# First phase entered with one batch ready, last normalisations of batch 0 in the last phase, end of batch 1 by token halves

**Trace summary.** The page is one execution under the profiler, slowest core; times in us unless marked ns, Lnnn a source line. Parts: engine busy times, 40 slices in busy tenths (PEclk is TensorE's granted clock), DMA queues, the critical chain, the costliest instruction groups (busy, mean ns, idle before and its releaser), DMA issues.

```text
span 1687.6 us, 30746 instructions
## 1 busy us (share of the span) xinstructions
PE 1291.9 (77%) x10906; PEld 985.1 (58%) x10906; DVE 1267.9 (75%) x2483; ACT 967.2 (57%) x1749; POOL 443.2 (26%) x640
## 2 busy tenths in 40 slices
PE   3477888888787788787788788888777878877872
PEld 2145666666665666665656656657656656655651
DVE  6579769769769869768868858868957967966834
ACT  5166557557557557557556656656746656655621
POOL 5221321322313312302402402412312222233215
PEclk9589789789799899889889989979969979968985
DMA  2333303303303203212122221121230230320000
GB/s 63 95 65 88 65 1 67 65 1 88 65 3 66 48 19 73 49 32 61 25 48 47 52 56 37 32 65 23 65 66 7 62 65 1 87 61 1 3 27 25
DMA packets 62323, 78.93 MB, mean 47 GB/s; under 512 B 10232, under 2 KB 49160, under 8 KB 57292
## 3 DMA queue, kind: packets, MB, share of 16 engines
q1 hardware_dynamic: 62160, 76.79, 20.6%
HBM read 11.36 MB, written 2.10 MB: 8 GB/s over the span
## 4 chain that ended last, share of the span: by engine, by line
PE 47%; DVE 29%; issue 9%; ACT 8%; DMA 4%; POOL 2%; SPq 1%; DVEq 0%; ACTq 0%; POOLq 0%
DVE plo L1428 10%; PE sums L753 9%; DVE mx L1409 6%; PE s L860 6%; PE s L736 5%; PE s L717 5%; PE work L870 5%; PE sums L747 3%; DMA km<-xn 3%; ACT probs L994 2%; PE work L634 2%; PE work L818 2%; DVE stats L1288 2%; PE work L804 2%; PE work L832 2%
## 5 line engine op out<-in xcount | busy, mean ns | idle before, releaser
L994 ACT ACTIVATE probs<-s 128x512 f32<-128x512 f32 (+1 forms) x768 | 437.0, 575 | 378.5 <-PE s L736 366.6
L1428 DVE TENSOR_TENSOR plo<-probs 128x512 bf16<-128x512 f32 (+1 forms) x768 | 547.7, 729 | 112.8 <-ACT probs L994 87.4
L1409 DVE TENSOR_REDUCE mx<-s 128x1 f32<-128x512 f32 (+3 forms) x600 | 346.7, 593 | 153.3 <-PE s L717 147.5
L736 PE MATMUL s<-qs,ks 128*128 128x128 f16 (+4 forms) x1584 | 310.9, 284 | 56.7 <-ACT probs L994 35.2
L717 PE MATMUL s<-km,xq 68*128 68x128 f16 (+5 forms) x1584 | 231.7, 253 | 92.3 <-DVE mx L1409 68.5
L753 PE MATMUL sums<-probs,vbh 128*96 128x128 bf16 (+4 forms) x2208 | 288.2, 247 | 4.9 <-DVE plo L1428 2.7
L753 PE MATMUL sums<-plo,vbh 128*96 128x128 bf16 (+4 forms) x2208 | 281.8, 245 | 0.0
L717 PEld LDWEIGHTS s<-km,xq 68*128 68x128 f16 x1584 | 123.8, 118 | 200.4 <-DVE mx L1409 112.8
L753 PEld LDWEIGHTS sums<-probs,vbh 128*96 128x96 bf16 x2208 | 206.1, 136 | 46.9 <-issue 23.7
L753 PEld LDWEIGHTS sums<-plo,vbh 128*96 128x96 bf16 x2208 | 198.7, 136 | 2.1
L736 PEld LDWEIGHTS s<-qs,ks 128*128 128x128 f16 x1584 | 134.9, 105 | 102.3 <-ACT probs L994 57.8
(11 more groups left out here) (128 smaller groups left out, 1916.3 us busy)
## 6 DMA issues: line engine op xcount, KB each, us to landing
ks<-hid SPq DMA_DIRECT2D x96, 256.0 KB, 4.3
xq<-hid SPq DMA_DIRECT2D x48, 256.0 KB, 3.9
ks<-k4lo SPq DMA_DIRECT2D x48, 256.0 KB, 3.7
qs<-q_hl SPq DMA_DIRECT2D x144, 64.0 KB, 2.9
km<-xn SPq DMA_DIRECT2D x24, 128.0 KB, 4.9
w_sb<-in_w SPq DMA_DIRECT2D x12, 256.0 KB, 3.6
rows_sb<-in_rows SPq DMA_DIRECT2D x6, 256.0 KB, 3.7
h<-in_x SPq DMA_DIRECT2D x2, 512.0 KB, 4.3
```

The lines of the kernel that those rows point to most:

```text
L736: mm = pe.matmul(dst if f == 0 else packed(dst, f, 5), ks[:, u, f, :, :].rearrange("p i j -> p (i j)"), rhs, start=True, stop=True)
L994: act.activation(probs[:, ph.buffer(n), 0:used], s2[:, c % 2, 0:used], ACT.Exp, scale=SCALE).then_inc(S.p_ready, 1)
L1409: ins = dve.tensor_reduce(mx[:, s, g:g + k], s1[:, c % 2, at:at + k * n].rearrange("p (k n) -> p k n", n=n), AX_X, ALU.max)
L1428: dve.tensor_tensor(plo[:, ph.buffer(n), 0:used], w, high, ALU.subtract).then_inc(S.lo_ready, 1)
```

**Timings so far.**

- time, median of 3 runs: 1694.08 us (1689.36 to 1694.49)
- time of the profiled execution: 1689.44 us
- its span: 1687.6 us
- PE, DVE, ACT, POOL busy share: 77%, 75%, 57%, 26%
- 42 to 85 us (first phase): PE, DVE, ACT, POOL busy us, granted clock: 21.18, 23.25, 6.45, 8.64, 0.54
- 1580 to 1600 us, the same: 14.94, 19.04, 12.01, 7.48, 0.91
- 1640 to 1660 us, the same: 1.77, 11.03, 3.88, 13.31, 0.56
- 1660 to 1688 us, the same: 8.47, 9.65, 6.70, 14.20, 0.62

**Computes.**

```python
x = x + 0.5 * ffn(layernorm(x))          # x: (2, 1024, 128) f32
x = x + attn(layernorm(x))               # 6 post-norm layers, then ln(h, lnf_g, lnf_b)
x = x + 0.5 * ffn(layernorm(x))

def ffn(x):                              # w: 128x128, rounded to 4-bit levels
    return x @ w + bias + (x @ a) @ b
def attn(x):
    h = x + pos_encoding
    for each layer:                      # 16 heads of 8, hidden width 512
        scores = (q @ k.T) * scale * smask   # smask[i, j] = (i & j) == 0
        h = ln(h + softmax(scores) @ v @ wo + bo, g1, b1)
        h = ln(h + gelu(h @ w1 + b1_) @ w2 + b2_, g2, b2)
    return ln(h, lnf_g, lnf_b)
```

**Change tried.** The prologue's common wait is replaced by waits of single engines. TensorE enters the first phase when `ln_ht0` and `constants` are there. The position add of batch 1 (`ln_h1`) goes from POOL to DVE, its transposes and their copy go into the first phase, and two copies of extra key rows (`ks`) go from DVE to POOL. SyncE issues the layer's weights ahead of the store of `x1`. ScalarE does batch 1's first normalisation ahead of its constants. In the last phase DVE does the last statistics and the final normalisation of batch 0 between its two turns of batch 1; the last transposes of the last layer are left out. In the epilogue DVE does the affine step, and batch 1 goes by halves of four tiles, with three stores instead of two.

```diff
             for k in range(2):
-                uses[TURN[k, g]].append((f"t{k + 1}", g))
+                if nxt or k == 0:
+                    uses[TURN[k, g]].append((f"t{k + 1}", g))
...
@@ SyncE, in run()
                 if nxt is not None:
                     attn_weights(nxt, nl)
+                if prev is None:
+                    after(sp, "x1b_0")
+                    after(sp, "x1b_1")
+                    sp.dma_start(x1d, x1.rearrange("p t d -> p (t d)")).then_inc(x1_out, 16)
+                    after(sp, "zero_xq")
...
@@ TensorE
             half_ffn("in")
-            for b in range(B):
-                turn_tokens("ln", b, h[:, b * TB:(b + 1) * TB, :], f"ln_h{b}")
+            turn_tokens("ln", 0, h[:, 0:TB, :], "ln_h0")
+            after(pe, "constants")
+            after(pe, "ln_ht0")
...
+                if cur == 0 and tb is None:
+                    after(pe, "ln_ht1")
+                    after(pe, "constants_g")
...
+                    if prev is None and i == at(AT_PROJECT) + 4:
+                        turn_tokens("ln", 1, h[:, TB:, :], "ln_h1")
...
-            all_ready(pe)
             phases(pe, run)
-            half_ffn("out")
+            def last_ffn(dst, tokens, ready, step):
+                after(pe, ready)
+                for t in range(len(tokens)):
+                    mm = pe.matmul(dst[:, t * P:(t + 1) * P], ht[:, tokens[t] * P:][:, 0:P], weff[:], start=True, stop=True)
+                did(mm, step)
+
+            turn_tokens("out", 0, xn1, "out_xn0")
+            last_ffn(sums, range(TB), "out_ht0", "out_f0")
+            for g in range(2):
+                after(pe, f"out_xn1{g}")
+                for i in range(4):
+                    last = pe.transpose(s2[:, g, i * P:(i + 1) * P], xn[:, 4 * g + i, :], ident_sb[:])
+                did(last, f"out_t1{g}")
+                last_ffn(work[:, g, :], range(TB + 4 * g, TB + 4 * g + 4), f"out_ht1{g}", f"out_f1{g}")
...
@@ ScalarE
+            norm_1("in")
             act.wait_ge(tables_in, 16 * 13)
-            after(act, "zeros")
             act.copy(ident_h[:], ident_sb[:])
             act.copy(mask7[:], mask7_f)
+            turned_1("in")
+            after(act, "zeros")
             for s in range(SETS):
                 act.copy(vbh[:, s, :, 64:96], head_block.unsqueeze(1).to_broadcast([P, G, 32]))
-            norm_1("in")
-            turned_1("in")
-            extra_keys(0)
             for b in range(B):
 
                 after(act, f"in_h{b}")
                 did(act.copy(x1[:, b * TB:(b + 1) * TB, :], h[:, b * TB:(b + 1) * TB, :]), f"x1_{b}")
+            extra_keys(0)
             did(extra_keys(1), "constants")
             norm_1("ln")
-            turned_1("ln")
...
                             permute_keys()
+                            if prev is None:
+                                turned_1("ln")
...
-            all_ready(act)
             phases(act, run)
-            norm_1("fin")
-            norm_1("out")
-            turned_1("out")
+            def norm_last(name):
+                after(act, f"{name}_rstd11")
+                for t in range(4, TB):
+                    ins = act.activation(xn[:, t, :], h[:, TB + t, :], ACT.Identity,
+                                         bias=minus_mean[:, 1, t:t + 1], scale=rstd[:, 1, t:t + 1])
+                did(ins, f"{name}_xn11")
+
+            norm_last("fin")
+            after(act, "out_t0")
+            did(act.copy(ht[:, 0:T], s1[:].rearrange("p g n -> p (g n)")), "out_ht0")
+            norm_last("out")
+            for g in range(2):
+                after(act, f"out_t1{g}")
+                did(act.copy(ht[:, T + g * BANK:][:, 0:BANK], s2[:, g, :]), f"out_ht1{g}")
...
@@ GpSimd
-            after(pool, "ln_xn1")
-            did(pool.tensor_tensor(h[:, TB:, :], xn1, hid[:, 0, :]..., ALU.add), "ln_h1")
...
+            for i in (2, 3):
+                ins = pool.tensor_copy(ks[96:P, i, :, :, :].rearrange("p g i j -> p g (i j)"),
+                                       kext[96:P, :].unsqueeze(1).to_broadcast([32, G, P]))
...
+                        if cur is None and i == MLP_AT + 1:
+                            after(pool, "fin_mv0")
+                            did(rsqrt(0, means=False), "fin_rstd0")
...
+            after(pool, "out_mv0")
+            did(rsqrt(0, means=False), "out_rstd0")
+            for g in range(2):
+                last_rstd("fin", g)
+            last_bias(slice(0, TB), "out_xn0", "out_bias0")
+            for g in range(2):
+                last_rstd("out", g)
+            for g in range(2):
+                last_bias(slice(TB + 4 * g, TB + 4 * g + 4), f"out_xn1{g}", f"out_bias1{g}")
...
@@ VectorE
-            for i in (2, 3):
-                ins = dve.tensor_copy(ks[96:P, i, :, :, :]..., kext[96:P, :]...)
-            did(ins, "constants_v")
+            after(dve, "ln_xn1")
+            after(dve, "x1_1")
+            did(dve.tensor_tensor(h[:, TB:, :], xn1, hid[:, 0, :]..., ALU.add), "ln_h1")
...
+                    if cur is None and nxt is None:
+                        if i == MLP_AT + 1:
+                            dve.wait_ge(Z.h_ready, 1)
+                            did(tile_stats(0), "fin_mv0")
+                        if i == MLP_AT + 4:
+                            after(dve, "fin_rstd0")
+                            done(norm_tiles(xn1, 0, range(TB)))
+                            scale_and_add(xn1, 0, range(TB), "fin_h0")
+                            did(tile_stats(0), "out_mv0")
...
+            for g in range(2):
+                r, hr = slice(4 * g, 4 * g + 4), slice(TB + 4 * g, TB + 4 * g + 4)
+                dve.wait_ge(odd.xn_ready[g], 2)
+                done(dve.tensor_tensor(h[:, hr, :], xn[:, r, :], rows_sb[:, 2:3, :]..., ALU.mult))
+                done(dve.tensor_tensor(h[:, hr, :], h[:, hr, :], rows_sb[:, 3:4, :]..., ALU.add))
+                did(tile_stats(1, tiles_of(g)), f"fin_mv1{g}")
+            after(dve, "out_rstd0")
+            did(norm_tiles(xn1, 0, range(TB)), "out_xn0")
+            for g in range(2):
+                if g == 0:
+                    after(dve, "fin_rstd10")
+                    done(norm_tiles(xn, 1, tiles_of(0)))
+                else:
+                    after(dve, "fin_xn11")
+                scale_and_add(xn, 1, tiles_of(g), f"fin_h1{g}")
+                did(tile_stats(1, tiles_of(g)), f"out_mv1{g}")
+            after(dve, "out_rstd10")
+            did(norm_tiles(xn, 1, tiles_of(0)), "out_xn10")
...
```

More of the change, by code:

```diff
@@ L467, in both, with halved @@
             return [f"{n}{b}" for b in range(B) for n in names]
+        def halved(name):
+            return [f"{name}1{g}" for g in range(2)]
         outer = {
             "v": ["zeros"] + both("in_mv") + ["amax", "amax_all", "scale", "weff", "fat", "lora", "in_xn0", "in_ht0"]
-                 + both("in_h", "ln_mv") + ["ln_xn0", "ln_h0", "ln_ht0", "constants_v"]
-                 + both("fin_mv") + ["fin_xn0", "fin_h0"] + both("out_mv") + ["out_xn0", "out_ht0"] + both("out_h"),
+                 + both("in_h", "ln_mv") + ["ln_xn0", "ln_h0", "ln_ht0", "ln_h1", "fin_mv0", "fin_h0", "out_mv0"]
+                 + halved("fin_mv") + ["out_xn0", "fin_h10", "out_mv10", "fin_h11", "out_mv11", "out_xn10", "out_h0"]
+                 + halved("out_h"),
             "p": ["amax_t", "amax_b", "fat_t", "lora_p"] + both("in_t") + both("in_f") + both("ln_t")
[L474 to L477, removed]
+                 + ["out_t0", "out_f0", "out_t10", "out_f10", "out_t11", "out_f11"],
+            "a": ["in_xn1", "in_ht1"] + both("x1_") + ["constants", "ln_xn1", "ln_ht1"]
+                 + ["fin_xn11", "out_ht0", "out_xn11"] + halved("out_ht"),
+            "g": ["zero_xq"] + both("in_rstd") + both("in_bias") + both("ln_rstd") + both("x1b_") + ["constants_g"]
+                 + ["fin_rstd0", "out_rstd0"] + halved("fin_rstd") + ["out_bias0"] + halved("out_rstd") + halved("out_bias"),
         }
@@ L480, in build @@
         outer_step = {name: (outer_sem[e], i + 1) for e, names_ in outer.items() for i, name in enumerate(names_)}
-        first_layer = {"v": "constants_v", "p": "ln_t1", "a": "ln_ht1", "g": "x1b_1"}
         def after(eng, step):
@@ L489, in did @@
             ins.then_inc(outer_step[step][0], 1)
-        def all_ready(eng):
-            for step in first_layer.values():
-                after(eng, step)
         xn1 = csum[:].rearrange("p (t d) -> p t d", t=TB)
@@ L617, in run @@
                     maxima_queries(S, 1)
-            after(sp, "x1b_0")
-            after(sp, "x1b_1")
-            sp.dma_start(x1d, x1.rearrange("p t d -> p (t d)")).then_inc(x1_out, 16)
             phases(sp, run)
-            for b in range(B):
[L624 to L627, removed]
+            after(sp, "out_h0")
+            sp.dma_start(out[0].rearrange("(t p) d -> p t d", p=P), h[:, 0:TB, :]).then_inc(stored, 16)
+            for g in range(2):
+                after(sp, f"out_h1{g}")
```

(77 more changed lines are left out.)

**Predicted.** The prediction took both ends as bound by a chain hopping from engine to engine, TensorE mostly idle; 15 us at the start plus 20 at the end made 35 of 1694, less some jitter: 1657 us, range 1649 to 1667.

**Outcome.** Run time went down by 1.7%.

The time fell from 1694.28 us (median of 4 runs, 1689.36 to 1694.72) to 1664.22 us (1662.64 to 1665.29): 30.1 us less, a recorded ratio of 0.9833 with a 95% interval of 0.9815 to 0.9851 (the two medians divide to 0.9823). The profiled execution after took 1663.48 us with a span of 1661.7 us. The one before took 1689.44 us, 4.8 us under its median, so the two traces show 26 of the 30 us.

The account below looks back on a forecast made before the run.

Parts of the forecast that it names:

- jitter of the base: Whole kernel: perhaps some deduction from the forecast time because the base varies from 1689 to 1694 us.
- The start: Start of the kernel: VectorE's first lower cast of the queries at about 43.9 instead of 59.15 us, 15 us sooner.
- The end: Epilogue: the last add ends at 1664 instead of 1683.9 us, 20 us sooner; batch 0's work fits VectorE's wait.
- The step that failed: Start of the kernel: moved transposes and key copies fall into idle time of TensorE and POOL; position add 1.2 us.
- such a collision: Both ends: POOL's key copies and VectorE's casts slow each other, epilogue waits cost more; 1695 us; same 0.02, slower 0.01.
- the last step: End of the epilogue: after ScalarE at 1660 us, its two copies and TensorE by halves run to 1663.3 us.
- The stages between: Between the two ends: all stages stay as they are, so only the two ends are counted.

**Why the prediction was nearly right, and where its sum missed.**

**What made the kernel faster.** Two chains at the ends became shorter. The changed start alone gave 12.3 us (1680.29 against 1692.63 us) and the changed end alone 17.8 us (1674.80), together the 30.1 us of the whole change (1694.28 to 1664.22). Forecast were 15 + 20 = 35 us and 1657 us, with a range of 1649 to 1667 that holds the time. The sum alone gives 1694 - 35 = 1659 us; the other 2 us were taken off for jitter of the base, which no run bears out (the kernel before had 1694.28 us). So the time lies 7.2 us above the forecast, and the sum is 4.9 us too large. The fall is clear of the noise, but with 1.7 per cent by the recorded ratio it is under the 2 per cent from which a kernel counts as faster here. To that outcome, "same", the prediction gave 0.02, although its own range lay in part above 1660.4 us, where the fall is under 2 per cent: its 0.97 for "faster" was too high.

**The start.** Expected was that the common wait for POOL's residual add (until 50.9 us) and the weights fetched behind it held the first projections, while batch 0's tokens had been ready at 41.9 us. That was right: the first lower cast of the queries moved from 59.15 to 44.40 us (43.9 forecast), and the first second-pass product from 97.20 to 83.25 us. The weights by themselves are worth 4.5 us (with only their issue moved ahead, 1689.65 against 1694.14 us); by difference the other 7.8 of the 12.3 us come with the removed common wait and the new order on the engines, which were not run apart.

**The end.** Expected was that batch 0's last normalisation fits into VectorE's 16.26 us of waiting for the second MLP product. That was right and is the larger part: with that work put back behind the last phase the kernel took 1675.23 us, 11.0 us more. By the traces the end, from the last denominator add to the end of the span, shrank by 15.9 us, from 85.48 to 69.57; with the work put back it took 80.2 us, so 10.7 of the 15.9 us are its own. By difference the other 5.2 us belong to the rest of the changed end (halves of batch 1, affine step on VectorE, three stores), which was not run apart.

**The step that failed.** The prediction took it that the moved key copies fall into idle time of POOL and cost nothing, and gave the end's normalisation of four tiles its length of before. POOL was idle, but VectorE was held up beside its work. Beside two key copies of POOL (8.13 us in all) the position add of batch 1 took 3.93 us and the spread of the queries 3.09; beside POOL's bias add (2.35 us) the normalisation of four tiles took 3.24 us. With the key copies begun after the spreads and the bias add put behind the last reciprocal deviations, the three took 1.23, 1.68 and 1.10 us, 6.25 us less together, and the kernel took 1658.2 us, 6.0 us less (4.4 if each kernel is held against the kernel before of its own set). By the traces the second pass began 3.2 us sooner and the end was 3.1 us shorter; of the 3.1 us, 0.9 go to a higher granted clock in TensorE's last product and not to VectorE. The prediction named such a collision only in its sentence on how the change might fail. That the start's term came out (14.75 of 15 us at the cast) is in part luck: two misjudgements cancelled. The prologue ran 4 us sooner (batch 0's tokens copied at 36.68 instead of 40.64 us), where 2 had been expected, so that ScalarE had normalised batch 1 at 40.4 us instead of the 42.6 forecast; the add behind it then took 2.7 us longer than the 1.2 forecast.

The Trainium skill, on the page "SBUF — State Buffer" in its section "Who interferes with whom", says that VectorE and GpSimd share a port pair which one operation holds for its whole length while the other is blocked, and that a VectorE operation with two SBUF inputs contends with a GpSimd operation that reads SBUF. The traces agree: the add of two SBUF tiles, begun at 40.44 us, ended at 44.37 us, 1.1 us after the end of POOL's first key copy (begun at 39.69 us, 3.59 us long), and it took 1.23 us once POOL's copies lay elsewhere.

**Two more terms of the sum.** The end was forecast to shrink by 20 us and shrank by 15.9. About 2 us of that are the slow normalisation. The rest is the last step: from ScalarE's last normalisation to the end of TensorE's last product the forecast allowed 3.3 us (1660 to 1663.3), and it took 6.2 us (1652.02 to 1658.22). TensorE did both halves in turn there at a granted clock of 0.50, with 2.08 us for the products of one half; that clock was not in the forecast. The last store gave 0.9 us back (the span ended 2.8 us behind the last add, 3.7 before). The other term is the first attention phase, put at no change; it grew by 3.9 us, as told below.

**The stages between.** The prediction left them as they were. From 180 to 1592 us that held, within 0.1 us in the profiled pair; in the other profiled runs the same stretch took 1411.5 to 1415.5 us, against 1411.9 before. But the first attention phase grew from 93.04 to 96.91 us, with the same instructions. The windows of the kernel after, in its middle (busy us of PE, PEld, DVE, ACT and POOL, each with its number of instructions, then granted clock, DMA share, GB/s):

```profile
100.00:104.00 4.00, 2.90 (x32) 2.10 (x32) 4.00 (x8) 2.64 (x5) 0.00 (x0) 0.98 0.01 2
104.00:106.00 2.00, 1.71 (x10) 1.34 (x11) 2.00 (x5) 0.00 (x0) 0.00 (x0) 0.50 0.00 0
106.00:108.00 2.00, 2.00 (x22) 1.81 (x21) 1.99 (x5) 0.60 (x1) 0.00 (x0) 0.50 0.00 0
108.00:110.00 2.00, 2.00 (x16) 1.64 (x15) 1.25 (x2) 0.60 (x1) 0.00 (x0) 0.50 0.03 8
```

and the whole phase before, and after:

```profile
97.20:190.24 93.04, 74.45 (x730) 54.86 (x730) 82.93 (x140) 63.05 (x120) 20.11 (x27) 0.94 0.31 69
```

```profile
83.25:180.16 96.91, 80.23 (x730) 59.50 (x730) 83.42 (x139) 63.07 (x119) 20.17 (x27) 0.87 0.30 67
```

The same 730 matmuls are busy 5.8 us longer at a mean granted clock of 0.87 instead of 0.94, and VectorE, the busiest engine there, is idle for 13.5 instead of 10.1 us. From 104 to 110 us TensorE stood at half its clock (1.2 instead of 2.4 GHz) after a stretch in which it had been busy for 2.90 of 4 us, and again from 118 to 120 and from 128 to 130 us; before, the clock was full from 105 to 185 us. The length of the phase goes with its mean granted clock. It took 96.7 to 97.1 us at 0.87: in the whole change, with the start alone and with batch 0's work back in the epilogue, which enter it at 83.3 to 83.8 us. It took 93.5 to 94.3 us at 0.92: with POOL's work moved (entry at 80.07 us), with the weights alone (93.36) and with the end alone (97.83); these have one or two shorter falls later, but not the long one near 104 us. So the long fall goes with an entry near 83.5 us in these runs, and not with the removed wait as such. No run changed the clock by itself; why it fell there is open.

**What to carry to other kernels.**

A common wait in front of a pipeline costs the time from the first stage's own inputs to the last step of anybody: look in the trace for which input the first stage really has last. A wait of 16 us on the busiest engine of a serial tail is room for independent work of the other batch; put back, that work cost 11.0 us, its own 9.2 us and most of a wait of 2.19 us for another engine. When work is moved to an idle GpSimd, count what VectorE does beside it: an idle engine isn't a free one, as three VectorE operations here took about two to three times as long beside it.

**What was not expected of the hardware.**

POOL's two key copies of 32 x 4096 elements took 8.13 us beside VectorE's add and spread, and 7.25 us beside VectorE's reductions of PSUM. Those did not change: the six reductions that ran beside the copies took 4.09 us, and all 16 of that stretch 10.49 us, against 10.51 us with the copies elsewhere. TensorE's granted clock fell to half for some 7 us from about 104 us in all three profiled runs that entered the first attention phase near 83.5 us, and the phase was 3.6 to 4.1 us longer in each than in the kernel before. With a later or an earlier entry only shorter falls came, or none.
